# New order of a tile's norm, bounds and exponentials, with five output operations on another engine

**Trace summary.** The page is one execution under the profiler, slowest core; times in us unless marked ns, Lnnn a source line. Parts: engine busy times, 40 slices in busy tenths (PEclk is TensorE's granted clock), DMA queues, the critical chain, the costliest instruction groups (busy, mean ns, idle before and its releaser), DMA issues. The chain is left out here.

```text
span 3071.8 us, 40454 instructions
## 1 busy us (share of the span) xinstructions
PE 2690.6 (88%) x10960; PEld 2041.1 (66%) x11024; DVE 2381.2 (78%) x3395; ACT 2108.1 (69%) x3107; POOL 480.2 (16%) x634
## 2 busy tenths in 40 slices
PE   5579999999999999998898889888998889896993
PEld 3467777777777777776776667666766667674662
DVE  4688888888888888888787878888887878862444
ACT  2577888888888888887777777767776777751331
POOL 3300000000000000000111111111111110112552
PEclk9789999999999999999999999999999999998996
DMA  9235555555555555555554455445554455421334
GB/s 242 47 79 127 129 130 128 129 130 130 129 130 130 130 130 129 129 128 121 131 128 106 110 126 130 112 106 119 130 124 104 113 129 130 109 80 47 115 120 137
DMA packets 107491, 371.10 MB, mean 121 GB/s; under 512 B 24512, under 2 KB 58304, under 8 KB 74560
## 3 DMA queue, kind: packets, MB, share of 16 engines
q1 hardware_dynamic: 91392, 320.35, 45.8%
q0 software_dynamic: 13824, 46.15, 3.8%
q10 hardware_dynamic: 2240, 4.20, 0.5%
HBM read 315.76 MB, written 54.85 MB: 121 GB/s over the span
## 5 line engine op out<-in xcount | busy, mean ns | idle before, releaser
L896 PE MATMUL ps_o<-wh,turnd 128*128 128x257 f32 x8192 | 1908.3, 388 | 82.0 <-DVE turnd L753 72.4
L896 PEld LDWEIGHTS ps_o<-wh,turnd 128*128 128x128 f32 x8192 | 1564.2, 194 | 383.2 <-DVE turnd L753 94.2
L622 ACT ACTIVATE ex<-raw,small 128x512 f32<-128x512 f32 x1024 | 678.2, 710 | 200.1 <-DVE small L739 199.5
L746 DVE TENSOR_TENSOR raw<-ex,raw 128x1024 f32<-128x1024 f32 x512 | 624.4, 1240 | 117.0 <-ACT raw L626 117.0
L626 ACT ACTIVATE raw<-raw,small 128x512 f32<-128x512 f32 x1024 | 676.1, 708 | 0.0
L716 DVE CUSTOM_DVE_ANT_0 raw<-t_sb,raw 128x2048 f32<-128x2048 f32 x256 | 583.2, 2279 | 100.6 <-ACT raw L612 100.6
L753 DVE STREAM_TRANSPOSE turnd<-raw 128x2048 f32<-128x2048 f32 x256 | 590.3, 2306 | 50.9 <-PE ps_o L896 50.8
L612 ACT ACTIVATE raw<-raw,small 128x2048 f32<-128x2048 f32 x256 | 503.6, 1992 | 64.0 <-DMA raw<-adj 47.9
L918 PE MATMUL ps_g<-wih,xnT 128*128 128x512 f32 x512 | 251.8, 615 | 7.5 <-issue 4.4
L926 PE MATMUL ps_g<-whh,hT 128*128 128x512 f32 x512 | 230.2, 592 | 1.2 <-ACT xp L643 1.2
L546 POOL TENSOR_TENSOR small<-small 128x1 f32<-128x1 f32 x64 | 67.3, 1052 | 970.6 <-DVE small L795 969.9
(11 more groups left out here) (174 smaller groups left out, 1926.8 us busy)
## 6 DMA issues: line engine op xcount, KB each, us to landing
raw<-adj SPq DMA_DIRECT2D x1024, 256.0 KB, 9.5
xp_dram<-xp POOLq DMA_DIRECT2D x64, 512.0 KB, 2.9
raw<-xp_dram SPq DMA_DIRECT2D x32, 512.0 KB, 3.5
wh<-x SPq DMA_DIRECT2D x32, 256.0 KB, 11.2
x_in<-x SPq DMA_DIRECT2D x64, 128.0 KB, 3.0
x_dram<-x POOLq DMA_DIRECT2D x64, 128.0 KB, 2.0
out<-wh SPq DMA_DIRECT2D x8, 1024.0 KB, 7.8
base_dram<-base POOLq DMA_DIRECT2D x32, 128.0 KB, 2.0
```

The lines of the kernel that those rows point to most:

```text
L622: nc.scalar.activation(ex[:, h, g % 2, :], raw[:, u, g, c * W:(c + 1) * W], ACT.Exp, bias=BOUND1[u][:, g:g + 1], scale=1.0)
L746: v.tensor_tensor(both, ex[:, h, :, :], both, ALU.max).then_inc(merged, 1)
L896: last = nc.tensor.matmul(ps_o[u][:, 0:D + 1], turnd[:, c % 2, b * P:(b + 1) * P], wh[:, c * BQ + b, 0:D + 1], start=c == 0 and b == 0, st ...
```

**Old kernel.**

- time, median of 3 runs: 3068.59 us (3067.35 to 3072.15)
- time of the profiled execution: 3073.43 us
- its span: 3071.8 us
- busy TensorE, VectorE, ScalarE, GpSimd: 88%, 78%, 69%, 16% of the span
- VectorE transposes of quarters (L753), 200 to 1200 us (warm): 104
- the same, 1600 to 2400 us (main): 74
- busy TensorE, VectorE, ScalarE, 700 to 1200 us (warm): 475.45, 432.81, 403.66 us of 500
- busy TensorE, VectorE, ScalarE, 2000 to 2500 us (main): 442.47, 404.92, 356.33 us of 500
- granted TensorE clock in these two: 1.00, 0.94

**Reference program.**

```python
# x: (8192, 256), adj: (8192, 8192) of 0.0 and 1.0
Wh = layernorm(x) @ W
e = leaky_relu(Wh @ a[:256] + (Wh @ a[256:]).T, 0.2)
e = e * mask + NEG * (1.0 - mask)                  # mask = adj > 0
x = x + elu(softmax(e, axis=1) @ Wh)
xin = layernorm(x)
hs = lstm(xin)                                      # 8192 steps, 256 wide
g = argmax(hs @ W_lin.T + b_lin, axis=-1)[..., None]
w = g * hs
inc = cumsum(w, axis=1)
x = x + 2.0 * hs + (inc - w) * fw_att + (inc[:, -1:, :] - inc) * bw_att
```

**Modification.** The five output operations (`forward_part`, `backward_part`) go from GpSimd to VectorE, the first three right behind the new state and the last two after the norm of the next tile. On VectorE the norm goes ahead of `pick`, part 3's `guard` and `spread_tops` go ahead of the transpose of quarter 2, the bounds ahead of the last `merge`s of the tile, and the transposes of quarters 3 and 0 move relative to the `merge`s. ScalarE copies the turned norm between two exponentials of quarter 3, and starts an exponential of the next tile before it copies the input product. TensorE turns the norm one block later and puts the small product for the bounds between the two halves of the input product.

```diff
--- before.py
+++ after.py
@@ -470,14 +470,6 @@
             body(L - 2, 0, 1, "main", True)
             body(L - 1, 1, 0, "main", True)
 
-        def prepared(n, u, c):
-
-            return (n, u, c + 2, 0) if c < 2 else (n + 1, 1 - u, c - 2, 1)
-
-        def turned_at(n, u, c):
-
-            return (n, u, c + 1, 0) if c < 3 else (n + 1, 1 - u, 0, 1)
-
         def quarter(u, c):
             return raw[:, u, :, c * W:(c + 1) * W]
 
@@ -553,52 +545,29 @@
                     hold(pool)
                     pool.dma_start(xp_dram[:, bass.ds(position, 1), :].rearrange("k o g -> k (o g)"), xp[:, :]).then_inc(in_stored, 16)
 
-                def forward_part(mm, u):
-
-                    if not (isinstance(mm, int) and mm == 0):
-                        pool.wait_ge(base_stored, at(mm, 16, 0))
-                    pool.wait_ge(picked, at(mm, 3, 6))
-                    nc.gpsimd.tensor_tensor(base[:, :], x1[:, :], h2[:, :], ALU.add).then_inc(x1_added, 1)
-                    nc.gpsimd.tensor_tensor(w3[:, :], S2[:, u, :], fb[:, 0, :], ALU.mult).then_inc(part_a, 1)
-                    pool.wait_ge(x1_added, at(mm, 1, 2))
-                    hold(pool)
-                    pool.wait_ge(part_a, at(mm, 3, 1))
-                    nc.gpsimd.tensor_tensor(base[:, :], base[:, :], w3[:, :], ALU.add).then_inc(part_a, 1)
-
-                def backward_part(mm, u):
-                    pool.wait_ge(part_a, at(mm, 3, 2))
-                    nc.gpsimd.tensor_tensor(w3[:, :], S2[:, 1 - u, :], fb[:, 1, :], ALU.mult).then_inc(part_a, 1)
-                    pool.wait_ge(part_a, at(mm, 3, 3))
-                    nc.gpsimd.tensor_tensor(base[:, :], base[:, :], w3[:, :], ALU.subtract).then_inc(base_ready, 1)
-
                 def store_base(mm, position):
                     pool.wait_ge(base_ready, at(mm, 1, 2))
                     hold(pool)
                     pool.dma_start(base_dram[:, bass.ds(position, 1), :].rearrange("k o d -> k (o d)"), base[:, :]).then_inc(base_stored, 16)
-
-                def output(mm, u, position):
-                    forward_part(mm, u)
-                    backward_part(mm, u)
-                    store_base(mm, position)
 
                 def turn(n, u, more, prev, late):
                     if prev:
                         m = n - 1
                         mm = m - WARM if prev == "main" else None
                         position = m - WARM if prev == "main" else m + OFF
-                        if late:
-                            output(mm - 1, u, position - 1)
                         finish_rstd(m)
                         finish_x(m, position)
+                        if late:
+                            store_base(mm - 1, position - 1)
                         finish_in(m, position)
 
                 for _ in tiles(pool, turn):
                     pass
-                output(L - 2 - WARM, 0, OFF - 2)
                 finish_rstd(L - 1)
                 finish_x(L - 1, OFF - 1)
+                store_base(L - 2 - WARM, OFF - 2)
                 finish_in(L - 1, OFF - 1)
-                output(L - 1 - WARM, 1, OFF - 1)
+                store_base(L - 1 - WARM, OFF - 1)
                 pool.wait_ge(base_stored, 16 * OFF)
                 pool.wait_ge(x1_stored, 16 * L)
                 pool.wait_ge(in_stored, 16 * L)
@@ -656,31 +625,40 @@
 
                 def turn(n, u, more, prev, late):
                     m = n - 1
-                    for c in range(QC):
-                        if prev and c == 1:
-                            x_turned(m)
-                        pn, pu, pc, ahead = prepared(n, u, c)
-                        if ahead <= more:
-                            exponentials(pn, pu, pc, 0)
-                        if prev and c == 0:
-                            elu(m)
-                        if prev and c == 3:
-                            cell_out(m)
-                        if ahead <= more:
-                            exponentials(pn, pu, pc, 1)
-                        if prev and c == 1:
-                            inputs(m)
-                        if prev and c == 2:
-                            gate_values(m)
-                        if c == 0 and more >= 1:
-                            mask(n + 1, 1 - u, 2)
-                            mask(n + 1, 1 - u, 3)
-                        if c == 3 and more >= 2:
-                            mask(n + 2, u, 0)
-                        if prev and c == 3:
-                            state_turned(m)
-                        if c == 3 and more >= 2:
-                            mask(n + 2, u, 1)
+
+                    exponentials(n, u, 2, 0)
+                    if prev:
+                        elu(m)
+                    exponentials(n, u, 2, 1)
+                    if more >= 1:
+                        mask(n + 1, 1 - u, 2)
+                        mask(n + 1, 1 - u, 3)
+
+                    exponentials(n, u, 3, 0)
+                    if prev:
+                        x_turned(m)
+                    exponentials(n, u, 3, 1)
+                    if more >= 1:
+                        exponentials(n + 1, 1 - u, 0, 0)
+                    if prev:
+                        inputs(m)
+
+                    if more >= 1:
+                        exponentials(n + 1, 1 - u, 0, 1)
+                        exponentials(n + 1, 1 - u, 1, 0)
+                    if prev:
+                        gate_values(m)
+
+                    if more >= 1:
+                        exponentials(n + 1, 1 - u, 1, 1)
+                    if prev:
+                        cell_out(m)
+                    if more >= 2:
+                        mask(n + 2, u, 0)
+                    if prev:
+                        state_turned(m)
+                    if more >= 2:
+                        mask(n + 2, u, 1)
 
                 for g in range(SETS):
                     mask(0, 0, g)
@@ -828,40 +806,72 @@
                     v.scalar_tensor_tensor(out=S2[:, 1 - u, :], in0=h2[:, :], scalar=LG, in1=S2[:, u, :],
                                            op0=ALU.mult, op1=ALU.add).then_inc(picked, 1)
 
+                def forward_part(mm, u):
+
+                    dve.wait_ge(picked, at(mm, 3, 3))
+                    v.tensor_tensor(w3[:, :], S2[:, u, :], fb[:, 0, :], ALU.mult).then_inc(part_a, 1)
+                    if not (isinstance(mm, int) and mm == 0):
+                        dve.wait_ge(base_stored, at(mm, 16, 0))
+                    dve.wait_ge(h_ready, at(mm, 1, WARM + 1))
+                    v.tensor_tensor(base[:, :], x1[:, :], h2[:, :], ALU.add).then_inc(x1_added, 1)
+                    dve.wait_ge(x1_added, at(mm, 1, 2))
+                    dve.wait_ge(part_a, at(mm, 3, 1))
+                    v.tensor_tensor(base[:, :], base[:, :], w3[:, :], ALU.add).then_inc(part_a, 1)
+
+                def backward_part(mm, u):
+                    dve.wait_ge(picked, at(mm, 3, 6))
+                    dve.wait_ge(part_a, at(mm, 3, 2))
+                    v.tensor_tensor(w3[:, :], S2[:, 1 - u, :], fb[:, 1, :], ALU.mult).then_inc(part_a, 1)
+                    dve.wait_ge(part_a, at(mm, 3, 3))
+                    v.tensor_tensor(base[:, :], base[:, :], w3[:, :], ALU.subtract).then_inc(base_ready, 1)
+
                 def turn(n, u, more, prev, late):
                     m = n - 1
                     mm = m - WARM if prev == "main" else None
-                    for c in range(QC):
-                        if prev and c == 0:
-                            divide(m, 1 - u)
-                        if prev and c == 3:
-                            new_cell(m)
-                        tn, tu, tc, ahead = turned_at(n, u, c)
-                        if ahead <= more:
-                            turn_blocks(tn, tu, tc)
-                        if prev and c == 0:
-                            if late:
-                                pick(mm - 1, u)
-                            normalise(m, mm)
-                        if prev and c == 3:
-                            new_state(m, mm)
-                        if c == 1 and more >= 1:
-                            guard(n + 1, 1 - u, 3)
-                            spread_tops(n + 1, 1 - u)
-                        pn, pu, pc, ahead = prepared(n, u, c)
-                        if ahead <= more:
-                            merge(pn, pu, pc, 0)
-                        if prev and c == 0:
-                            normalised(m)
-                        if ahead <= more:
-                            merge(pn, pu, pc, 1)
-                        if c == 0 and more >= 1:
-                            guard(n + 1, 1 - u, 2)
-                        if c == 1 and more >= 1:
-                            bounds(n + 1, 1 - u)
-                        if c == 3 and more >= 2:
-                            guard(n + 2, u, 0)
-                            guard(n + 2, u, 1)
+
+                    if prev:
+                        divide(m, 1 - u)
+                    turn_blocks(n, u, 1)
```

(73 more changed lines are left out.)

**Forecast.** No engine is full; a ring of waits between engines, with GpSimd in it in the main part, bounds a tile. 3068.6 - 81 (main) + 0 (warm) = 2988, plus 4 for small waits: 2992 us, range 2950 to 3035 us.

**After the run.** The kernel now needs 1.1% more time.

The kernel after takes 3101.76 us (median of 4 runs, 3099.91 to 3103.66) against 3068.53 us before (3067.35 to 3072.15). The ratio is 1.0106, with a 95% interval of 1.0089 to 1.0124: it is slower by about 1%, or 33.2 us. Both profiled executions are close to these times (spans of 3071.8 and 3101.2 us).

What follows compares the result with a forecast made beforehand.

Steps and rivals of the forecast that it cites:

- the norm's power stands behind five output operations on GpSimd: Main tile: GpSimd's queue delays the power, idling VectorE 2.48 us and TensorE 4.45 us; the change removes these waits.
- VectorE has room for five operations of about 0.41 us: Main tile: VectorE gains about 2.1 us of operations, loses 3.1 us idle; its work becomes 37 to 38 us.
- a ring of waits: Main tile's new limit: load 12.6 us, mask and guard 4.3, VectorE from division to last transpose 23.6; together 40.6 us.
- The load takes 12.6 us in that ring: Main tiles: 12.6 us from load start to second mask; with the ring's other parts, 2.6 us saved per tile, 81 us.
- the 40.6 us forecast: Main tile's estimated length after the change, set by load, mask, guard and VectorE's stretch, against a mean of 43.2 us before.
- The warm tiles have the same work in the ring: Warm tiles, without output operations, already limited by the load ring at 38.5 us: change 0, give or take 10 us.
- A small new wait of 1 to 2 us: TensorE's bounds product, now before the input product's second half, may wait for VectorE; 4 us in all added for such waits.
- The strongest way to the other side: Last transpose or second guard 2 us later per warm tile (64 us), main gain only 31 us: about 3100 us; slower: chance 0.05.

**Why the prediction was wrong.**

The change is slower by 33.2 us because it moves a 512 KB store, that of the LSTM's input product, onto the start of the load of the next adjacency tile. ScalarE copies the product later than it did, so the store is issued 0.5 us behind the load's first issue instead of 5.5 us ahead of it. The second mask needs the first half of the load. It then starts 14.6 us behind the load's first issue in the mean of the warm tiles, and not 12.6 us. The warm tiles have this load on their path and become 2.35 us longer each, 75.2 us in all. This outweighs what the move of the five operations gains in the main part, where the net is 43.2 us less. With nothing but the store's start moved behind that mask, the changed kernel takes 2977.93 us and not 3101.76: the collision costs 123.8 us in all. Put into the kernel before, with nothing else changed, the same collision costs 104.9 us.

Point by point:

- **In the main part the norm's power stands behind five output operations on GpSimd and holds up VectorE and TensorE, and the change ends this: right.** The power now runs 6.1 us after the division starts and not 11.4 us, and VectorE's 2.48 us and TensorE's 4.45 us of idle time are gone. With the five operations moved alone and the order left as it was, the kernel took 2977.74 us, 90.9 us less than before.
- **VectorE has room for five operations of about 0.41 us: right.** They take 0.42 us each in the trace, the main tile with them alone moved was shorter (43.0 to 40.1 us), and over 2000 to 2500 us VectorE is busy for 428.98 us of 500.
- **Behind TensorE's wait a ring of waits, from the load through mask, guard and VectorE's stretch to the last transpose and so to the next load, becomes the limit: right in its shape.** In the main part ScalarE's idle time for the load went from 2.3 to 73.2 us in 800 us. From second mask to division the ring has 4.4 us (forecast 4.3), and from division to load 22.9 us (forecast 23.6).
- **The load takes 12.6 us in that ring, 2.6 us gained in each of 31 main tiles, 81 us: the failed step, first time.** The 12.6 us was read from a trace in which this store did not run beside the load, and carried over as if it were fixed. It is 14.5 us in the mean of the main tiles after. The main part gained 43.2 us, 1.4 us a tile. With the store moved behind the second mask it takes 1235.0 us for 31 tiles, 39.8 each, a gain of 96.9 us: the 40.6 us forecast was even somewhat high for the mechanism without the collision.
- **The warm tiles have the same work in the ring, so 0, give or take 10 us: the failed step, second time, and the one that turned the sign.** The stretch from division to load is indeed nearly the same, 21.5 us before and 21.8 us after. The load was taken at its old length again, and the warm tiles took 75.2 us more. With the store moved behind the second mask 8.4 us of this are left, within the 10 us.
- **A small new wait of 1 to 2 us where the bounds product comes before the second half of the input product: mis-sized.** It shows as 11.3 us over 19 main tiles, 0.6 us each. That it lengthens a tile is not shown.
- **The strongest way to the other side, the second guard 2 us later in each warm tile, 64 us, and a main gain of 1 us a tile, 3100 us: this is nearly what was measured** (2.35 and 1.4 us a tile, 3101.8 us). The second guard is indeed later, as its mask is. But the cause was taken to be the new order, with VectorE full, and neither holds: with the order kept and only the store moved, nearly all of it is gone. That the time fits so well is in part luck. No row was read for the store, and this way got a chance of 0.05. The rows for it were there: where the store stands against the load in the trace before, and that the diff puts ScalarE's copy, which releases that store, behind an exponential that waits for a `merge`, and that `merge` behind the bounds.

The Trainium skill ("DMA: Bandwidth & Descriptors", section "Issuing engines are not separate DMA queues") says that transfers started by ScalarE, SyncE or GpSimd end up on the same 16 DMA engines and interleave. The trace agrees: the store comes from GpSimd's queue and the load from SyncE's, and side by side the store lands in 7.3 us and not 2.9, while the second mask of the load comes 2.0 us later. How much of the 2.0 us is shared transfer and how much is the slower start (the load's eighth issue 4.5 us behind its first and not 3.5, and the DMA engines busy for 0.27 and not 0.67 of the first 4 us) was not taken apart.

**What to carry to other kernels.**

A duration of a transfer read from a trace holds only for the traffic beside it. When a diff moves the operation that releases a store, follow the store as well: look up when it was issued, what load of the same period is waited for, and whether the two now start together; here the price was 2.0 us of waiting for a store of 0.524 MB, a little less than the 2.3 us that its bytes would take at the load's rate of 224 GB/s. A store that nobody waits for can be held back until the part of the load that somebody does wait for has landed, which cost one wait here and took the changed kernel from 3101.8 to 2977.9 us. Judge the parts of a change apart: moving five operations off a queue that held the norm back was worth 90.9 us, and the new order around it brought nothing net but the collision.

**What the runs showed of the hardware that was not expected.**

- A store held off until the second half of the load still lands slowly (median 7.6 us and not 2.9), but costs the kernel nothing that shows: its time is 2977.93 us, as with a store that has landed before the load starts (2975.95 us). Here it counts which half of the load it meets.
- TensorE's granted clock is 0.94 over 2000 to 2500 us before, 0.98 after, and 1.00 in the three kernels without the collision (the store held back, the copy put back, the five operations moved alone). Over 700 to 1200 us it is 1.00 before, 0.96 after and 0.97 with the collision put into the kernel before. Behind the 4.45 us idle stretch of the main tile before, the clock is at 0.50, the lower of its two levels (1.2 GHz), from 2014 to 2016 us, and the next 8 matmuls of a block spread over 3.26 us (2013.08 to 2016.34). In the main tile after, without the idle stretch, the same block takes 1.91 us (from 2033.02 us). So the collision brings a lower clock with it in the warm part. Little of the loss can be the clock's own: load and mask take 2.0 of the 2.3 us a warm tile loses, and all the engines together the other 0.3.
